# Softplus of dt, its running sums and their rows taken whole, ahead of the convolutions of B, C and x

**Profiler page.** The page is one execution under the profiler, slowest core; times in us unless marked ns, Lnnn a source line. Parts: engine busy times, 40 slices in busy tenths (PEclk is TensorE's granted clock), DMA queues, the critical chain, the costliest instruction groups (busy, mean ns, idle before and its releaser), DMA issues. The chain is left out here.

```text
span 2348.0 us, 42980 instructions
## 1 busy us (share of the span) xinstructions
PE 2162.5 (92%) x11718; PEld 1745.7 (74%) x11718; DVE 1528.3 (65%) x2954; ACT 1435.9 (61%) x2961; POOL 1376.5 (59%) x1242
## 2 busy tenths in 40 slices
PE   5799996799999999999888999999999997689997
PEld 3687774688888888888766788888888886467776
DVE  6432266577777777777967777777777776742226
ACT  5133323777777777777556777777777773513332
POOL 2876341566676666666516667666666663387623
PEclk8899997899999999999988999999999998789999
DMA  9655351443334333343214333333433340266536
GB/s 345 244 181 176 114 163 42 104 128 96 95 103 112 99 88 112 102 106 83 81 30 124 95 93 106 108 102 85 114 101 106 84 113 10 99 237 189 166 127 197
DMA packets 204904, 285.32 MB, mean 122 GB/s; under 512 B 16288, under 2 KB 148458, under 8 KB 204816
## 3 DMA queue, kind: packets, MB, share of 16 engines
q1 hardware_dynamic: 185936, 219.18, 31.5%
q0 software_dynamic: 18880, 65.02, 8.9%
HBM read 225.43 MB, written 58.72 MB: 121 GB/s over the span
## 5 line engine op out<-in xcount | busy, mean ns | idle before, releaser
L2015 PE MATMUL mamba_p_proj<-mamba_xt_lo,mamba_in_hi 128*128 128x512 f32 x1056 | 458.4, 434 | 1.6 <-DVE mamba_bc L1688 1.1
L1688 DVE SCALAR_TENSOR_TENSOR mamba_xs<-mamba_p_proj,mamba_taps,mamba_xs 128x511 f32<-128x511 f32 (+2 forms) x384 | 285.4, 743 | 260.8 <-ACT mamba_xs L1437 251.9
L2017 PE MATMUL mamba_p_proj<-mamba_xt_hi,mamba_in_lo 128*128 128x512 f32 x1056 | 417.7, 396 | 0.0
L2016 PE MATMUL mamba_p_proj<-mamba_xt_hi,mamba_in_hi 128*128 128x512 f32 x1056 | 415.2, 393 | 0.0
L1310 POOL TENSOR_TENSOR mamba_xend<-mamba_xdt,mamba_to_end_g 128x512 f32<-128x512 f32 x128 | 134.0, 1047 | 377.0 <-DVE mamba_xdt L1748 319.7
L1316 POOL TENSOR_TENSOR mamba_mix<-mamba_mix,mamba_scores 128x512 f32<-128x512 f32 x256 | 325.4, 1292 | 15.8 <-ACT mamba_mix L1503 15.8
L1499 ACT ACTIVATE mamba_mix<-mamba_cum_l,mamba_cum_g 128x128 f32<-128x128 f32 x1024 | 324.7, 389 | 4.4 <-PE mamba_p_y L2123 1.0
L2049 PE MATMUL mamba_p_out<-mamba_out_lo,mamba_g_hi 128*128 128x512 f32 x512 | 220.0, 430 | 22.6 <-DVE mamba_total L1719 18.3
L660 DVE TENSOR_TENSOR ffn_h<-ffn_p_gu,ffn_sil 128x256 f32<-128x256 f32 x110 | 46.8, 425 | 295.6 <-ACT ffn_sil L545 295.2
L2017 PEld LDWEIGHTS mamba_p_proj<-mamba_xt_hi,mamba_in_lo 128*128 128x128 f32 x1056 | 200.3, 190 | 46.8
L2015 PEld LDWEIGHTS mamba_p_proj<-mamba_xt_lo,mamba_in_hi 128*128 128x128 f32 x1056 | 201.6, 191 | 41.0 <-DVE mamba_bc L1688 2.0
(11 more groups left out here) (338 smaller groups left out, 5183.0 us busy)
## 6 DMA issues: line engine op xcount, KB each, us to landing
mamba_cum_l<-mamba_cum_rows SPq DMA_DIRECT2D x128, 512.0 KB, 5.3
mamba_rise<-mamba_exp_rows SPq DMA_DIRECT2D x256, 128.0 KB, 3.4
ffn_xs<-slots_in SPq DMA_DIRECT2D x78, 256.0 KB, 2.6
slots_out<-ffn_y SPq DMA_DIRECT2D x78, 256.0 KB, 2.4
mamba_raw_x<-in_t SPq DMA_DIRECT2D x34, 512.0 KB, 4.4
mamba_raw_z<-in_t SPq DMA_DIRECT2D x32, 512.0 KB, 5.2
mamba_raw_out<-out_t SPq DMA_DIRECT2D x32, 512.0 KB, 4.7
slots_out<-ffn_xs SPq DMA_DIRECT2D x1, 9984.0 KB, 42.8
```

The source lines that it names most:

```text
L1688: dve.scalar_tensor_tensor(dst[:, i:BLK], p_proj[:, ct, 0:BLK - i], tap[:, 0, j:j + 1], dst[:, i:BLK], ALU.mult, ALU.add).then_inc(s_conv, 1)
L2015: pe.matmul(bank, in_hi[:, piece, kk, :], xt_lo[:, kk, c], start=(kk == 0), stop=False)
L2016: pe.matmul(bank, in_hi[:, piece, kk, :], xt_hi[:, kk, c], start=False, stop=False)
L2017: last = pe.matmul(bank, in_lo[:, piece, kk, :], xt_hi[:, kk, c], start=False, stop=(kk == KT - 1))
```

**Old kernel.**

- Median of 3 runs: 2348.37 us (2346.89 to 2354.07)
- Profiled execution, its own time: 2349.75 us
- Its span: 2348.0 us
- Busy PE / PEld: 2162.5 us (92%) / 1745.7 us (74%)
- Busy DVE / ACT / POOL: 1528.3 (65%) / 1435.9 (61%) / 1376.5 us (59%)

**Reference program.**

```python
x = x + 0.5 * ffn(layernorm(x))            # x: 2 batches x 1024 positions x 512
x = x + mamba2(layernorm(x))               # the middle phase
x = x + 0.5 * ffn(layernorm(x))

def mamba2(h):                              # 64 heads of 64, state 128
    proj = h @ W_in.T
    z, xBC, dt = proj[..., :4096], proj[..., 4096:8448], proj[..., 8448:]
    xBC = silu(causal_conv4(xBC) + conv_b)  # four taps, each channel alone
    x, B, C = xBC[..., :4096], xBC[..., 4096:4224], xBC[..., 4224:]
    dt = softplus(dt + dt_bias)
    A_cum = cumsum(dt * -exp(A_log))        # within chunks
    Y_diag = (C B^T * exp(A_cum_l - A_cum_s), lower triangle) @ (x * dt)
    states = B^T @ (exp(A_last - A_cum) * x * dt)
    Y_off = C @ carried_states * exp(A_cum)
    g = (Y_diag + Y_off + D * x) * silu(z)
    return (g * rsqrt(mean(g * g) + eps) * norm_w) @ W_out.T
```

**Modification.** Nothing is computed anew; instructions change places on three engines. On VectorE all ten steps of the polynomial come in one piece, then the two steps that finish dt and the decay, and the copy of the running sums comes between the first convolutions. On TensorE the running sums, the last column's spread and the transposes stand ahead of the second block's projections of B and C. On ACT the copies and exponentials of the rows stand ahead of the second block's first taps, and the square root of the batch before comes after the Silus.

```diff
 ACT
                 tap_bc(k, 0, 1)
-                for ct in range(CT):
-                    tap_bc(k, 1, ct)
-                first_round(k, x=True)
                 U0, V_first = unit(k, 0, 0)
-                silu_bc(0, 0)
-                silu_bc(0, 1)
-                rows_of_b(0)
-                silu_bc(1, 0)
-                tap_x(k, 0, 0, 0, k == 0)
-                rows_of_b(1)
-                if k > 0:
-                    rms_root(k - 1)
-                act.wait_ge(s_soft, (k + 1) * SOFT_STEPS)
-                act.activation(spare, one[:, :], ACT.Exp)
                 for j, bank in enumerate((p_tr[0:HEADS, :], p_y_next[0:HEADS, :])):
...
+                tap_bc(k, 1, 0)
                 act.wait_ge(s_clamp, (k + 1) * 2)
                 act.activation(to_end[:, :, :], to_end[:, :, :], ACT.Exp).then_inc(s_exps, 1)
+                tap_bc(k, 1, 1)
+                first_round(k, x=True)
+                silu_bc(0, 0)
+                silu_bc(0, 1)
+                rows_of_b(0)
+                silu_bc(1, 0)
+                tap_x(k, 0, 0, 0, k == 0)
+                rows_of_b(1)
                 tap_x(k, 0, 0, 1, k == 0)
                 for ct in range(CT):
                     silu_x(k, 0, 0, ct)
                 silu_z(U0, 0, 0, True)
                 silu_bc(1, 1)
+                if k > 0:
+                    rms_root(k - 1)
                 act.activation(spare, one[:, :], ACT.Exp)
 VectorE
                 last_out(0)
-                log1p(0, 1, 2)
-                (the other steps of log1p, between conv_bc(0, 0), (0, 1), (1, 0) and last_out(1), (2), (3))
+                log1p(*range(len(LOG1P)))
                 step(dve.tensor_tensor(v, r, m, ALU.add))
...
-                conv_bc(1, 1, 1)
-                if k > 0:
-                    mean_square(k - 1)
+                conv_bc(0, 0, 1)
                 dve.wait_ge(s_cum, k + 1)
                 dve.tensor_copy(cum[:, :, :], ...).then_inc(s_cumc, 1)
-                conv_bc(1, 1, 2)
-                conv_bc(1, 1, 3)
+                conv_bc(0, 0, 2)
+                conv_bc(0, 0, 3)
                 dve.wait_ge(s_last, k + 1)
...
+                (conv_bc(0, 1), last_out(1), conv_bc(1, 0), last_out(2), conv_bc(1, 1), last_out(3))
                 conv_x(k, 0, 0, 0, range(1, TAPS))
+                if k > 0:
+                    mean_square(k - 1)
+                conv_x(k, 0, 0, 1, range(1, TAPS))
                 mask(0)
-                conv_x(k, 0, 0, 1, range(1, TAPS))
 TensorE
                 project_bc(0, 0)
                 project_bc(0, 1)
-                last_out(1, 2)
-                project_bc(1, 0)
-                last_out(3)
-                project_bc(1, 1)
-                if k > 0:
-                    mean_square(k - 1)
-                turn_b(0)
-                project_x(k, 0, 0, 0, first=True)
-                turn_b(1)
+                last_out(1)
                 pe.wait_ge(s_soft, (k + 1) * SOFT_STEPS)
-                pe.wait_ge(s_browc, k * 2 + 1)
                 pe.matmul(p_y_flat, causal[:, :], work[0], start=True, stop=True).then_inc(s_cum, 1)
-                pe.wait_ge(s_vec, VECTORS)
-                score(0)
                 pe.wait_ge(s_cumc, k + 1)
-                pe.wait_ge(s_browc, k * 2 + 2)
                 (the last column's spread and the transposes of the running sums)
+                project_bc(1, 0)
+                last_out(2)
+                project_bc(1, 1)
+                last_out(3)
+                turn_b(0)
+                project_x(k, 0, 0, 0, first=True)
+                if k > 0:
+                    mean_square(k - 1)
+                pe.wait_ge(s_exps, k * 2 + 1)
+                turn_b(1)
+                pe.wait_ge(s_vec, VECTORS)
+                score(0)
                 project_x(k, 0, 0, 1, first=True)
                 project_z(k, 0, 0, 0)
                 pe.wait_ge(s_cumtc, (k + 1) * 4)
-                pe.wait_ge(s_exps, k * 2 + 1)
-                pe.wait_ge(s_clamp, k * 2 + 1)
+                pe.wait_ge(s_browc, k * 2 + 2)
                 rows(k, 0, 0, 0, first=True)
```

More of the change, by code:

```diff
@@ L1939, in _ @@
                 last_out(0)
-                log1p(0, 1, 2)
[L1941 to L1951, removed]
-                last_out(3)
-                log1p(9)
+                log1p(*range(len(LOG1P)))
                 dve.wait_ge(s_soft, soft + len(LOG1P))
@@ L1972, in _ @@
                 step(dve.tensor_scalar(to_end[:, :, :], to_end[:, :, :], 0.0, None, ALU.min))
+                for i in range(1, TAPS):
+                    conv_bc(0, 1, i)
+                last_out(1)
+                for i in range(1, TAPS):
+                    conv_bc(1, 0, i)
+                last_out(2)
+                for i in range(1, TAPS):
+                    conv_bc(1, 1, i)
+                last_out(3)
                 def mask(j):
```

**Outcome.** The edit cost 0.84% of the run time.

The changed kernel takes 2369.11 us (median of 9 runs, 2363.72 to 2371.75) against 2347.84 us (10 runs of the kernel before, 2345.63 to 2354.11). The ratio is 1.0084, with a 95% interval of 1.0072 to 1.0097: 21 us slower, and outside the forecast range. The profiled execution has a span of 2366.8 us, and every engine's busy time is nearly the same (PE 2162.9 us, DVE 1531.9, ACT 1430.7, POOL 1376.5). The loss is waiting.

The account below looks back on a forecast made before the run. A chain over DVE, ACT, TensorE and the queue was taken to pace the middle phase's opening in each batch. Later exponents cost about 2.5 plus 3.5 us, less 1 for the queue: 2353.5 us, range 2344 to 2362.

Parts of the forecast that it names:

- the two terms of the sum: Opening of the middle phase: ACT's exponents start later, costing about 2.5 us in the first batch and 3.5 in the second.
- softplus taken whole ends near 396: First batch, VectorE: ten polynomial steps of about 0.7 us in one piece end near 396; rows stored some 12 us earlier.
- TensorE would idle about 4 us: Opening, TensorE: idle for about 4 us before the running sums, with the second block's projections following them.
- the sums stood at 409.0: Kernel before, first batch: polynomial steps spread among the convolutions, so the running-sum matmul stands at 409.0 us.
- the wait of 5 us for the stored exponentials falls away: First product with dt, at 424.06 us before: its 5.03 us wait for the rows of exponentials to be stored goes.
- its removal gains nothing by itself: First product with dt: it comes at 423 to 425 us behind x's later convolution, one wait exchanged for another.
- turning B moves to 410.5: First batch, TensorE: turning B moves from 402.87 to about 410.5 us because Silu does; projections of x follow.
- exponents are 2 to 4 us late in the first batch and 3 to 5 in the second: ACT's exponents begin at 424.5 to 426.5 us, not 422.05; in the second batch at 1231 to 1233, not 1227.67.
- about 1 us returns with less traffic on the queue: Transfer of the next weights: rise rows no longer share its queue, so some delay may return, 1 us in the sum.
- The strongest case on the other side: x projections right behind the second block's at full clock: 5 us wait gained in both batches, 2340 us; faster by over 0.3%: 0.12.

**Why the prediction was wrong.**

The forecast was 2353.5 us, within 0.3% of 2347.8, with a range to 2362; measured were 2369.1, 0.84% slower. The forecast time lay on the right side, but the outcome with the most weight (0.52) was a difference within 0.3%. Of the two orders that hold the path it named one, TensorE's; the other, and the size, it missed.

The main cause: the second block's projections of B and C start 12.4 us later in the first batch (18.7 us after the bias addition of dt, before 6.35). Behind them the turning of B is late by 11.7 us, and x's second first tap and ACT's exponents by 8 us; in the second batch the exponents are late by 12 us. Two orders hold the projections, and either is enough. With VectorE's polynomial taken whole as the only change, the convolutions free the banks late, TensorE idles 9.38 us for them, and the kernel takes 2365.3 us. With TensorE and ACT in the new order, running sums early, and the polynomial's first four steps left in pieces, the projections stand behind sums that wait for softplus 9.85 us, and it takes 2373.3 us.

- The step that failed is the start of the second block's projections, and with it the two terms of the sum, about 2.5 us in the first batch and 3.5 in the second, for the delay of ACT's exponents: measured were 7.9 and 11.7 us. That is 13.6 of the 15.6 us by which the forecast was short. The forecast had B turned at 410.5; in the changed kernel this comes 9.6 us after the projections' start (415.68 - 406.04), so it had them start near 400.9. They started at 406.04, or 405.0 once the 1.1 us by which the whole phase started later is taken off: 4.1 us late, 2.7 of them from softplus and 1.4 from the sums.
- That softplus taken whole ends near 396: too early by 2.7 us. With the last step that makes the decay it ended at 399.8, or 398.7 with the same shift taken off. The sum took 0.7 us for each step; nine steps took 8.40 us, as two of them lasted up to 1.66 us beside GpSimd's subtractions, and the two steps that finish dt and the decay took another 1.4 us.
- That TensorE would idle about 4 us: it idled 7.04 us in the first batch and 5.88 in the second.
- The price of the sums themselves on TensorE was too low. The forecast states no term for the chain of product, copy, product and transposes, and its times leave about 4.9 us between softplus and the projections, with the lower clock only later, at x. From 399.86 until the projection at 406.04 it took 6.2 us: the two products 2.08 and 2.07 us, where they had taken 1.02 and 1.12 us. TensorE's granted clock was 1.00 from 387.30 to 392.00, ahead of the idle time, and 0.50, the 1.2 GHz level, from 399.80 to 405.50. The Trainium skill (TensorE: Matmul & The Clock Gate, "Part 1: The HAM clock gate") says that TensorE's clock is halved after idle time; here the trace agrees. With 24 matmuls that nothing reads laid before the sums the whole kernel recovered 5.5 us by the medians, though the profiled executions do not show where.
- That the sums stood at 409.0 because the polynomial was spread among the convolutions: softplus and decay had ended at 405.42 (404.73 + 0.69), and the product began at 408.99 without a wait, behind the turning of B and a projection of x. TensorE's own order held it, and it was this ready work that the change put behind the wait for softplus.
- That the wait of 5 us for the stored exponentials falls away: right. The first product with dt waits 0.69 us for TensorE instead. That its removal gains nothing by itself: only partly. With the exponentials in a tile of their own and nothing else moved, the kernel gained 4.8 us; the trace does not show at which step.
- That turning B moves to 410.5: measured 415.68 (414.6 with the shift taken off), after the same wait of 3.94 us for Silu as before. The chain behind the projections' start was forecast rightly; it began 4 us later than forecast.
- That exponents are 2 to 4 us late in the first batch and 3 to 5 in the second: 8 and 12 us. In the second batch the square root and its table load (0.21 and 1.28 us), now just ahead of them, make the distance from x's second tap 7.7 us where it was 6.5. The tap itself is 10.4 us late, where it was 8 in the first batch. The new order also lays the mean square of the batch before (1.84 us) and a wait of 1.32 us for it between x's two projections; no run moved it back, so its share is not known.
- That about 1 us returns with less traffic on the queue: nothing did. ACT waited 8.24 us for the next weights, before 8.15.

The strongest case on the other side, x's projections right behind the second block's and 2340 us, did not come about: the second block's were themselves held.

**What to carry to other kernels.**

A chain pulled ahead in a program is pulled ahead on every engine it touches, and each engine then holds all later work while the chain's other engines compute; before moving it, lay the work that is already ready into each of those waits, and count the clock that TensorE loses in them. Pieces of a long elementwise chain between the operations that free a bank are not untidiness: here they kept the next projection running. When a transfer's wait is only the price of a shared tile, first try to give the data another tile (here 4.8 us gained) before reordering for it.

**What the runs showed of the hardware.**

A dependent chain of nine VectorE operations with two inputs in SBUF and 512 elements took 8.40 us when GpSimd's subtractions fell into it, though six such steps, in the kernel with the first four in pieces, took 4.32 us (0.72 each) when GpSimd ran nothing. VectorE's timeline of the changed kernel, from a narrow window, and GpSimd's; below them the six steps:

```profile
392.13 3.31 DVE L1929 SCALAR_TENSOR_TENSOR mamba_dt<-mamba_dt,mamba_scores 128x512 f32<-128x512 f32 x2
...
391.64 3.26 POOL L1292 TENSOR_TENSOR mamba_in_lo<-mamba_raw_z,mamba_in_hi 128x512 fp32r<-128x512 f32 x2 [27.38 <-ACT mamba_in_hi L1526]
```

```profile
393.13 4.32 DVE L1929 SCALAR_TENSOR_TENSOR mamba_dt<-mamba_dt,mamba_scores 128x512 f32<-128x512 f32 x6
```

The two long steps lie where GpSimd works. The Trainium skill (SBUF — State Buffer, "Who interferes with whom") says that a VectorE instruction with two SBUF inputs contends with a GpSimd instruction that reads SBUF; by that rule these steps waited for GpSimd, and the trace agrees, though no run took GpSimd's work away.

TensorE's clock fell here after short gaps. With the 24 matmuls laid before the sums TensorE was busy for 5.60 us in the first batch; then gaps of 1.62 and 0.78 us around a product of 1.13 us were followed by a product of 1.86 us and transposes of 1.06 us. The granted clock was 1.00 at the first product (398.30 to 399.40) and 0.54 behind it (400.20 to 403.60). In the second batch gaps of 0.47 and 0.78 us left them at 1.12 and 0.60 us, and the clock at 1.00 (1210.70 to 1214.30). No run changed the gaps alone, so this shows what stood before the fall and not its rule.
